# Four graph layers on one core: values and scores of the last layer from one matmul, and its first tiles placed between the third layer's last block rows

## The chip, the cores and the metric

One NeuronCore of a Trainium2 chip runs the whole kernel. The metric is the time of one execution on the device, in microseconds; the median of three runs is given. An execution has a span (first to last instruction of the profile) and some time around it.

## The reference, cut to what matters

Four residual layers on x (8 batches, 1024 nodes, 128 features), each followed by a layer norm over the features. The change touches the seam between the third (L2) and the fourth (L3).

```python
def _L0_gnn_ref(inputs, graph, W, b_lin, b):       # self-attention, scores masked by the graph
    h = jnp.einsum('bnc,cd->bnd', inputs, W) + b_lin
    ...
def _L1_gnn_ref(...):                              # graph convolution, two batch norms over b*n
    ...
def _L2_gnn_ref(x, W, adj, bias):                  # diagonal, upper and lower part of adj, own W each
    h = jnp.einsum('bjf,kfo->kbjo', x, W)
    out = jnp.einsum('ij,bjo->bio', adj_0, h[0]) + jnp.einsum('ij,bjo->bio', adj_1, h[1]) + jnp.einsum('ij,bjo->bio', adj_2, h[2])
    return out + bias[None, None, :]

def _L3_gnn_ref(h, adj_matrix, W, a):
    Wh = jnp.einsum('bnf,fo->bno', h, W)
    a1, a2 = (a[:Fout, 0], a[Fout:, 0])
    s1 = Wh @ a1
    s2 = Wh @ a2
    e = s1[:, :, None] + s2[:, None, :]
    e = jnp.where(e >= 0, e, ALPHA * e)
    e = jnp.where(adj_matrix[None] == 0, -jnp.inf, e)
    attention = jax.nn.softmax(e, axis=-1)
    return jnp.einsum('bij,bjo->bio', attention, Wh)

x = _layernorm(x + _L0_gnn_ref(...)); x = _layernorm(x + _L1_gnn_ref(...))
x = _layernorm(x + _L2_gnn_ref(...)); x = _layernorm(x + _L3_gnn_ref(...))
```

## The kernel before

Nodes are cut into NT = 8 tiles of P = 128 rows. `X` holds all batches in SBUF. Each engine has its own hand-written instruction stream, and semaphores order the streams against each other; nothing is scheduled by a tool. Within an engine the order is the order of the code.

**Third layer (L2), second group.** For batches 4 to 7, `agg(1, nb)` on TensorE makes output block row nb: 18 matmuls over the adjacency `AT` and the projected features `H` into one half of `psS[1]`. `g_stats(1, nb)` on VectorE adds it to `X` and takes the norm statistics of that block row. `x_diag(b)` on GpSimd adds the diagonal part. `g_lnexp`/`g_refine` make scale and shift; the normalization of batches 0 to 3 stands on ScalarE (L1052), that of 4 to 7 is spread by `last_norm` over ScalarE, VectorE and GpSimd during steps 3 to 6 of the last layer's batch 0. `H` shares its memory with parts of the arena that the last layer uses for `PT`, `U`, `OT` and `Y`.

**Last layer (L3).** `att_pe`, `att_act`, `att_dve` each give a `body(k)` for one batch k, in eight steps r = 0 to 7. Batch 0 is written out, batches 1 to 6 run in a loop of three turns with two bodies each, batch 7 and an eighth body for what is left are written out again. `l3(first)` is a body with only the preparation of batch 0; `prep` spreads its steps over the block rows. Per batch:
- preparation of the next batch, on TensorE: steps 0 and 2 transpose X (L363, into `psB`), ScalarE copies to `xT` (L415); step 3 multiplies each tile of `xT` with `wa`, four columns (L383), ScalarE copies to `scol` (L428); step 4 transposes the scores of the other node into `psS[1 - p]` (L331), from where the masks read them; steps 6 and 7 multiply with `w3` (L401) for the values `hN`, copied at L432. In the trace each of these matmuls is two instructions.
- tile r: VectorE masks (L565), GpSimd makes the row maxima of a pair of tiles (L814, L819) and the leaky slope's part U (L822), VectorE weights (L571), ScalarE takes the exponential (L452), and in step r + 1 TensorE transposes the tile (L302), ScalarE copies it to `PT` (L482), in its queue ahead of the next exponential. `T` has four slots: mask r waits for the transposes of tile r - 4.
- values: products of `hN` and `PT` into `psO` (L321), in steps 5 to 7 and 0 for the first half and in steps 1 to 3 of the next body for the second; L348 transposes back in steps 1 and 4; VectorE makes the output rows (L596 to L606) in steps 3 and 6; GpSimd normalizes (L832) in steps 5 and 7; SyncE stores.
- SyncE copies X of the next batch to `xs` (L707), each body's copy ahead of its two stores, which wait for the norms of that body.

## Time and profile before

| | us |
|---|---|
| median of 3 runs | 839.02 (838.56 to 840.36) |
| the profiled execution | 838.32 |
| its span | 836.3 |
| TensorE busy in the span | 759.6 (91%) |
| VectorE | 625.4 (75%) |
| ScalarE | 559.1 (67%) |
| GpSimd | 243.1 (29%) |

The last block row of the third layer ends near 573 us of the span, the last layer's masks start at 576, its loop runs from about 611, and its last batch's stores end the span. Busy shares are means over layers of different make; the chain of waits follows the end back to its causes, and a timeline row gives start, duration, engine, line and operands, then how long the engine had been idle and who released it. PE is TensorE, DVE is VectorE, ACT ScalarE, POOL GpSimd, SP SyncE.

### The profile page before, as it was taken

The page shows a single profiled execution, that of the slowest core. Times are in us where ns is not written, and L with a number is a line of the kernel's source. Part 1 is how long each engine was busy: PE and PEld are TensorE (multiplying, and loading weights), DVE is VectorE, ACT ScalarE, POOL GpSimd, SP SyncE. Part 2 cuts the span into 40 slices and gives each one's busy share as a digit, 9 for nine tenths or more (in the row PEclk, how much of TensorE's full clock was granted, in tenths as well). Part 3 has the DMA queues.
Part 4 walks back from the last instruction along what each step waited for, and adds up shares of the span by engine and source line. Part 5 has one row for each costly group of instructions (what it writes and reads, how often), then busy time and mean ns, then how long its engine had stood idle before and what let it go on. Part 6 is the DMA issues. An engine that isn't in the chain of part 4 may idle for free.

```text
span 836.3 us, 12895 instructions
## 1 busy us (share of the span) xinstructions
PE 759.6 (91%) x3498; PEld 524.6 (63%) x3498; DVE 625.4 (75%) x1630; ACT 559.1 (67%) x1179; POOL 243.1 (29%) x353
## 2 busy tenths in 40 slices
PE   5799999999999999997958898996999999899974
PEld 2566666666667668884435675685765666666542
DVE  2677777877869866775878786546988988898973
ACT  6978677776867765666729535932777777777761
POOL 0110000000000000002026522302867867867761
PEclk9999999999999999998969999998699999999998
DMA  9431011020000000000000000000001001101000
GB/s 327 160 127 50 2 51 50 0 75 0 0 0 0 1 1 0 0 1 0 0 0 1 2 1 0 26 26 0 2 26 52 27 36 38 50 13 38 26 25 25
DMA packets 22967, 26.35 MB, mean 32 GB/s; under 512 B 1168, under 2 KB 18832, under 8 KB 22928
## 3 DMA queue, kind: packets, MB, share of 16 engines
q1 hardware_dynamic: 22928, 25.90, 9.1%
q8 instruction: 16, 0.26, 0.1%
q14 instruction: 23, 0.19, 0.1%
HBM read 17.50 MB, written 4.19 MB: 26 GB/s over the span
## 4 chain that ended last, share of the span: by engine, by line
PE 36%; DVE 14%; ACT 5%; issue 5%; POOL 3%; DMA 1%; DVEq 0%; POOLq 0%; SPq 0%; ACTq 0%
PE psO L321 8%; PE psS L860 7%; PE psS L943 6%; PE psT L302 4%; PE psS L889 4%; DVE arena L565 2%; ACT H L1042 2%; PE psB L383 2%; DVE arena L596 1%; DVE arena L571 1%; ACT arena L1044 1%; ACT arena L452 1%; DVE stats L602 1%; PE psT L870 1%; POOL small L814 1%
## 5 line engine op out<-in xcount | busy, mean ns | idle before, releaser
L321 PE MATMUL psO<-arena 128*128 128x512 f32 x512 | 240.4, 596 | 0.8 <-ACT arena L493 0.8
L482 ACT COPY arena<-psT 128x512 f32<-128x512 f32 x256 | 138.3, 591 | 91.4 <-PE psT L302 91.4
L302 PE MATMUL psT<-ident,arena 128*128 128x128 f32 x1024 | 139.4, 281 | 24.3 <-ACT arena L452 23.8
L452 ACT ACTIVATE arena<-arena,negmax 128x1024 f32<-128x1024 f32 x128 | 148.8, 1162 | 12.4 <-POOL negmax L819 11.8
L302 PEld LDWEIGHTS psT<-ident,arena 128*128 128x128 f32 x1024 | 119.9, 144 | 50.0 <-ACT arena L452 24.9
L321 PEld LDWEIGHTS psO<-arena 128*128 128x128 f32 x512 | 88.7, 192 | 68.7 <-issue 68.6
L571 DVE SCALAR_TENSOR_TENSOR arena<-arena,scol 128x1024 f32<-128x1024 f32 x64 | 89.4, 1397 | 11.1 <-POOL arena L822 11.1
L822 POOL TENSOR_SCALAR arena<-arena,scol 128x1024 f32<-128x1024 f32 x64 | 78.0, 1221 | 60.6 <-DVE small L565 60.6
L551 DVE SCALAR_TENSOR_TENSOR arena<-psS,G 128x1024 f32<-128x1024 f32 x64 | 77.8, 1216 | 20.3 <-PE psS L269 18.6
L751 POOL TENSOR_SCALAR negmax<-rowmax 128x1 f32<-128x1 f32 x64 | 12.3, 193 | 260.9 <-DVE rowmax L557 260.9
L557 DVE CUSTOM_DVE_ANT_0 arena<-psS,arena 128x1024 f32<-128x1024 f32 x64 | 78.4, 1225 | 11.2 <-DVE arena L551 8.8
L565 DVE CUSTOM_DVE_ANT_0 arena<-psS,G 128x1024 f32<-128x1024 f32 x64 | 77.6, 1214 | 2.8 <-issue 2.1
L267 PE MATMUL psS<-FR 128*128 128x512 f32 x128 | 66.0, 516 | 0.0
L943 PE MATMUL psS<-H,AT 128*128 128x512 f32 x256 | 62.9, 393 | 2.9 <-issue 1.6
L860 PE MATMUL psS<-AT,FR 128*128 128x512 f32 x256 | 59.3, 389 | 0.0
L943 PEld LDWEIGHTS psS<-H,AT 128*128 128x128 f32 x256 | 47.5, 188 | 13.8 <-issue 2.2
L860 PEld LDWEIGHTS psS<-AT,FR 128*128 128x128 f32 x256 | 48.0, 188 | 9.9
L269 PE MATMUL psS<-FR 128*128 128x512 f32 x128 | 50.7, 396 | 0.0
L596 DVE SCALAR_TENSOR_TENSOR arena<-psB,rsum,X 128x128 f32<-128x128 f32 x128 | 36.0, 342 | 19.4 <-PE psB L348 19.0
L268 PE MATMUL psS<-FR 128*128 128x512 f32 x128 | 50.5, 394 | 0.0
L925 PE MATMUL psS<-wl2S,arena 128*128 128x384 f32 x128 | 44.6, 501 | 3.0 <-DVE H L1207 2.9
L832 POOL TENSOR_SCALAR arena<-arena,rstd,nbias 128x128 f32<-128x128 f32 x64 | 41.7, 662 | 17.0 <-DVE nbias L659 17.0
(159 smaller groups left out, 1159.1 us busy)
## 6 DMA issues: line engine op xcount, KB each, us to landing
arena<-xt_dram SPq DMA_DIRECT2D x8, 512.0 KB, 3.6
X<-adj_dram SPq DMA_DIRECT2D x4, 1024.0 KB, 9.8
X<-adjt_dram SPq DMA_DIRECT2D x4, 1024.0 KB, 10.9
X<-x_dram SPq DMA_DIRECT2D x8, 512.0 KB, 4.2
arena<-X SPq DMA_DIRECT2D x8, 512.0 KB, 2.9
out_dram<-arena SPq DMA_DIRECT2D x16, 256.0 KB, 2.3
...
```

The source lines that it names most:

```text
L267: nc.tensor.matmul(o, hi[:, cs], hi[:, cc], start=True, stop=False)
L302: tr = nc.tensor.transpose(psT[half][:, m * P:(m + 1) * P], T[:, tile % 4, blk * P:(blk + 1) * P], ident[:])
L321: mm = nc.tensor.matmul(psO[:], hN[:, q, m, :], PT[:, hq, m, :], start=(m == 0), stop=(m == NT - 1))
L452: nc.scalar.activation(T[:, r % 4, :], T[:, r % 4, :], ACT.Exp, bias=negmax[:, i:i + 1], scale=-1.0 if L == 3 else 1.0, accum_out=sums[:, ...
L482: nc.scalar.copy(PT[:, hq, half * HT:(half + 1) * HT, j * P:(j + 1) * P], v4(psT[half][:])).then_inc(A["pt_done"], 1)
L551: nc.vector.scalar_tensor_tensor(U[:, r % 2, :], psS[r % 2][:], 0.0, G[:, r, :], EQ, ALU.max).then_inc(A["zero_done"], 1)
L557: nc.vector.tensor_tensor_reduce(t_now, psS[r % 2][:], U[:, r % 2, :], 1.0 / (DOWN * DOWN), -3e38, ALU.subtract, ALU.max, rowmax[:, i:i + ...
L565: nc.vector.tensor_tensor_reduce(t_now, psS[p][:], G[:, r, :], 1.0, CLAMP, ALU.add, ALU.min, small[:, 0, r:r + 1]).then_inc(A["mask_done"], 1)
L571: nc.vector.scalar_tensor_tensor(T[:, rl % 4, :], T[:, rl % 4, :], scol[:, q, rl, 0:1], U[:, rl % 2, :], ALU.add, ALU.min).then_inc(A["w_d ...
L822: nc.gpsimd.tensor_scalar(U[:, r % 2, :], T[:, r % 4, :], 0.2, scol[:, k.p, r, 1:2], ALU.mult, ALU.add).then_inc(A3["u_ok"], 1)
L860: mm = nc.tensor.matmul(psS[p][:, q * HN:(q + 1) * HN], FR[:, p, part, m * P:(m + 1) * P], AT[:, m, q * HN:(q + 1) * HN], start=(m == 0 an ...
L943: mm = nc.tensor.matmul(a_bank(i), a_blk, H[:, 2 * part + kind, m, :], start=(j + part == 0), stop=(j == len(terms) - 1 and part == 1))
```

## The change

Weights and score vectors lie side by side in `w3a` (128 + 4 columns), so one matmul per tile gives values and scores. Tiles 6 and 7 go into `psB` in step 3, tiles 0 to 2 and 3 to 5 into the two halves of `psS[1 - p]` in step 4; ScalarE copies 264, 396 and 396 columns to `hN`, whose rows are now 132 wide, and `scol` is a view of it. The transposes of the scores move from step 4 to step 6. The arena grows by 1 KB, `U` lies in a part of `H` that is not read after block row 3. The preparation of batch 0 moves to block rows 0 to 3, the first step of body 0 behind block row 5. VectorE masks tiles 0 to 3 of batch 0 between the statistics of block rows 4 to 7, and ScalarE takes their exponentials ahead of body 0. `last_norm` goes one step later. The norms of batches 0 to 3 move to GpSimd, around the last `x_diag`s. SyncE loads X two batches ahead.

```diff
-        w0, w3 = sb("w0", [P, C]), sb("w3", [P, C])
+        w0, w3a = sb("w0", [P, C]), sb("w3a", [P, WS])
+        w3, wa = w3a[:, 0:C], w3a[:, C:WS]
...
-        REG = {0: attention_regions(8, 12, 20, 36, 44, 76, 80), 3: attention_regions(56, 60, 68, 32, 0, 40, 44)}
+        REG = {0: attention_regions(8, 12, C, 20, 36, 44, 16, 76, 80), 3: attention_regions(56, 60, WS, 68.25, 16, 0, 24, 40, 44)}
+        scol = REG[3][1][:, :, :, C:WS]
...
-            for t in {3: (0, 1), 4: (2, 3), 5: (4, 5), 6: (6, 7)}.get(r, ()):
+            for t in {4: (0, 1), 5: (2, 3), 6: (4, 5), 7: (6, 7)}.get(r, ()):
...
-                    if L == 3 and r == 4 and k.nxt:
-
-                        pe.wait_ge(A["s_ok"], b + 2)
-                        if k.prev:
-                            pe.wait_ge(A["mask_done"], b * NT)
-                        for t in range(NT):
-                            tr = nc.tensor.transpose(psS[1 - p][:, t * P:(t + 1) * P],
-                                                     scol[:, 1 - p, t, 2:3].broadcast_to([P, P]), ident[:])
-                        tr.then_inc(A["sb_ps"], 1)
+                    if L == 3 and k.nxt:
+                        def values_and_scores(bank, tiles):
+                            for j, t in enumerate(tiles):
+                                mm = nc.tensor.matmul(bank[:, j * WS:(j + 1) * WS], xT[:, t * P:(t + 1) * P], w3a[:],
+                                                      start=True, stop=True)
+                            mm.then_inc(A["hn_ps"], 1)
+
+                        if r == 3:
+                            pe.wait_ge(A["xt_ok"], b * 2 + 4)
+                            values_and_scores(psB, (6, 7))
+                        if r == 4:
+                            if k.prev:
+                                pe.wait_ge(A["mask_done"], b * NT)
+                            for h in range(2):
+                                values_and_scores(psS[1 - p][:, h * HN:(h + 1) * HN], range(3 * h, 3 * h + 3))
+                        if r == 6:
+
+                            pe.wait_ge(A["hn_ok"], b * 3 + 6)
+                            for t in range(NT):
+                                tr = nc.tensor.transpose(psS[1 - p][:, t * P:(t + 1) * P],
+                                                         scol[:, 1 - p, t, 2:3].broadcast_to([P, P]), ident[:])
+                            tr.then_inc(A["sb_ps"], 1)
...
-                            pe.wait_ge(h32_ok if L == 0 else A["s_ok"], b * 2 + 4 if L == 0 else b + 2)
+                            pe.wait_ge(h32_ok if L == 0 else A["hn_ok"], b * 2 + 4 if L == 0 else b * 3 + 4)
...
-                            if k.cur:
-                                pe.wait_ge(A["hn_ok"], b * 2 + 2)
...
-                    if L == 3 and r == 3:
-
-                        pe.wait_ge(A["xt_ok"], b * 2 + 4)
-                        for t in range(NT):
-                            mm = nc.tensor.matmul(psB[:, t * 4:t * 4 + 4], xT[:, t * P:(t + 1) * P], wa[:],
-                                                  start=True, stop=True)
-                        mm.then_inc(A["s_ps"], 1)
-                    if r in (6, 7):
-                        if L == 0:
-                            pe.wait_ge(h32_ok, b * 2 + 4)
+                    if L == 0 and r in (6, 7):
+                        pe.wait_ge(h32_ok, b * 2 + 4)
                         if r == 7:
                             pe.wait_ge(A["hn_ok"], b * 2 + 3)
                         elif k.prev:
                             pe.wait_ge(A["y0_ok"], b * 2)
-                        else:
-                            pe.wait_ge(h32_ok if L == 0 else A["s_ok"], b * 2 + 4 if L == 0 else b + 2)
                         for t in range(HT):
                             tt = (r - 6) * HT + t
-                            o, xt = psB[:, t * P:(t + 1) * P], xT[:, tt * P:(tt + 1) * P]
-                            if L == 0:
-                                mm = nc.tensor.transpose(o, xt, ident[:])
-                            else:
-                                mm = nc.tensor.matmul(o, xt, w3[:], start=True, stop=True)
+                            mm = nc.tensor.transpose(psB[:, t * P:(t + 1) * P], xT[:, tt * P:(tt + 1) * P], ident[:])
                         mm.then_inc(A["hn_ps"], 1)
+                    if L == 3 and r == NT - 1 and k.prev:
+                        pe.wait_ge(A["y0_ok"], b * 2)
...
-                if L == 3 and r == 3:
-                    act.wait_ge(A["s_ps"], b + 2)
-                    nc.scalar.copy(scol[:, 1 - p, :, :].rearrange("p t k -> p (t k)"),
-                                   psB[:, 0:NT * 4]).then_inc(A["s_ok"], 1)
-                if r in (6, 7):
+                if L == 3:
+                    for r_at, bank, tiles in ((3, psB[:], (6, NT)), (4, psS[1 - p][:, 0:HN], (0, 3)),
+                                              (4, psS[1 - p][:, HN:N], (3, 6))):
+                        if r == r_at:
+                            t0, t1 = tiles
+                            act.wait_ge(A["hn_ps"], b * 3 + {6: 4, 0: 5, 3: 6}[t0])
+                            nc.scalar.copy(hN[:, 1 - p, t0:t1, :],
+                                           bank[:, 0:(t1 - t0) * WS].rearrange("p (t c) -> p t c", c=WS)).then_inc(
+                                               A["hn_ok"], 1)
+                if L == 0 and r in (6, 7):
                     act.wait_ge(A["hn_ps"], b * 2 + r - 3)
                     nc.scalar.activation(hN[:, 1 - p, (r - 6) * HT:(r - 5) * HT, :], v4(psB[:]), ACT.Copy,
-                                         scale=1.0 / DOWN if L == 0 else 1.0).then_inc(A["hn_ok"], 1)
+                                         scale=1.0 / DOWN).then_inc(A["hn_ok"], 1)
...
+            def l3_load(b, q):
+                sp.dma_start(xs[:, q].rearrange("p t c -> p (t c)"), xall(b)).then_inc(A3["x_in"][q], 16)
+
+            def l3(k, load):
+                if load:
                     if k.index is None:
                         sp.wait_ge(e_x4, 4)
                     else:
-                        sp.wait_ge(e_x, k.b + 2)
-                    if k.prev:
-                        sp.wait_ge(A3["xt_ps"], k.b * 2)
+                        sp.wait_ge(e_x, 3) if k.index == 0 else sp.wait_ge(e_x4, 4)
+                    sp.wait_ge(A3["xt_ps"], k.b * 2 + 2)
                     alone(sp)
-                    sp.dma_start(xs[:, 1 - k.p].rearrange("p t c -> p (t c)"), xall(k.b + 1)).then_inc(
-                        A3["x_in"][1 - k.p], 16)
+                    l3_load(k.b + 2, k.p)
                 if k.prev:
 
                     for h in range(2):
...
                         sp.dma_start(outv[:, bass.ds((k.b - 1) * NT + h * HT, HT), :], REG[3][6][:, h]).then_inc(
                             A3["out_ok"][h], 16)
 
-            for_batches(sp, B, l3)
+            for b in range(2):
+                sp.wait_ge(e_x, b + 1)
+                l3_load(b, b)
+            l3(Batch(0, 0, 0, B), True)
+            with sp.Fori(0, (B - 4) // 2) as i:
+                l3(Batch(i * 2 + 1, i, 1, B), True)
+                l3(Batch(i * 2 + 2, i + 1, 0, B), True)
+            for b in range(B - 3, B + 1):
+                l3(Batch(b, b // 2, b % 2, B), b < B - 2)
...
-            for b in range(4, B):
-                x_diag(b)
+            pool.wait_ge(a_nw, 1)
+            for b in range(4):
+                alone(pool)
+                for t in range(NT):
+                    i = b * NT + t
+                    n = norm_pool(X[:, b, t, :], rstdg[:, 0, i:i + 1], nbiasg[:, 0, i:i + 1])
+                n.then_inc(e_x, 1)
+                if b < 2:
+                    x_diag(4 + 2 * b)
+                    x_diag(5 + 2 * b)
 
             _, _, T, U, _, _, Y = REG[3]
 
-            def norm_pool(x, scale, bias):
-                return nc.gpsimd.tensor_scalar(x, x, scale, bias, ALU.mult, ALU.add)
+            pool.wait_ge(a_ps, NT + 4)
...
-            l3, first = att_pe(pe, 3, A3), Batch(-1, -1, 1, B)
-            prep = {3: (0,), 4: (1, 2), 5: (3,), 6: (4, 5), 7: (6, 7)}
+            l3, first, zeroth = att_pe(pe, 3, A3), Batch(-1, -1, 1, B), Batch(0, 0, 0, B)
+            prep = {0: (0,), 1: (1, 2), 2: (3, 4, 5), 3: (6, 7)}
             for nb in range(NT):
                 agg(1, nb)
                 l3(first, prep.get(nb, ()))
+                if nb == 5:
+                    l3(zeroth, (0,))
             pe.wait_ge(a_y, 2 * NT)
-            batches(pe, B, l3)
+            l3(zeroth, range(1, NT))
+            later_batches(pe, B, l3)
...
-            act.wait_ge(a_nw, 1)
-            alone(act)
-            for b in range(4):
-                for t in range(NT):
-                    i = b * NT + t
-                    n = norm_act(X[:, b, t, :], rstdg[:, 0, i:i + 1], nbiasg[:, 0, i:i + 1])
-                n.then_inc(e_x, 1)
-
-            l3, first = att_act(act, 3, A3), Batch(-1, -1, 1, B)
+            l3, exponentials = att_act(act, 3, A3)
             act.wait_ge(rb_ok, B)
-            l3(first)
-            g_lnexp(1)
-
-            def l3_and_norm(k):
-                for r in range(NT):
-                    l3(k, (r,))
-                    if k.index == 0:
-                        last_norm(act, norm_act, 2, r, e_x4)
-
-            batches(act, B, l3_and_norm)
+            l3(Batch(-1, -1, 1, B))
+            for r in range(HT):
+                if r == HT - 1:
+                    g_lnexp(1)
+                exponentials(0, 0, r)
+            for r in range(NT):
+                l3(Batch(0, 0, 0, B), (r,), r >= HT)
+                last_norm(act, norm_act, 2, r, e_x4)
+            later_batches(act, B, l3)
...
-            for nb in range(NT):
-                g_stats(1, nb)
...
-            def l3_and_norm(k):
-                for r in range(NT):
-                    l3(k, (r,))
-                    if k.index == 0 and r == 1:
-                        g_refine(1)
-                    if k.index == 0:
-                        for q in range(2):
-                            last_norm(dve, norm_dve, q, r, e_x4)
-                    if k.index is None and r == 0:
-                        dve.wait_ge(e_x4, 4)
-
-            batches(dve, B, l3_and_norm)
+            for nb in range(HT):
+                g_stats(1, nb)
+            for r in range(NT):
+                if r < HT:
+                    g_stats(1, HT + r)
+                l3(Batch(0, 0, 0, B), (r,))
+                if r == HT:
+                    g_refine(1)
+                for q in range(2):
+                    last_norm(dve, norm_dve, q, r, e_x4)
+
+            def l3_later(k):
+                l3(k, range(2))
+                if k.index is None:
+                    dve.wait_ge(e_x4, 4)
+                l3(k, range(2, NT))
+
+            later_batches(dve, B, l3_later)
```

TensorE at the last four block rows (`psS<-H,AT` and `psS<-H,agHL` are a block row; `psB<-ident,arena` transposes X). Before:

```order
L943 MATMUL psS<-H,AT 128x512 x8
L363 MATMUL psB<-ident,arena 128x128 x4
L943 MATMUL psS<-H,AT 128x512 x6
L943 MATMUL psS<-H,agHL 128x512 x2
L943 MATMUL psS<-H,AT 128x512 x10
L363 MATMUL psB<-ident,arena 128x128 x4
L943 MATMUL psS<-H,AT 128x512 x4
L943 MATMUL psS<-H,agHL 128x512 x2
L943 MATMUL psS<-H,AT 128x512 x12
L383 MATMUL psB<-wa,arena 128x4 x8
L943 MATMUL psS<-H,AT 128x512 x2
L943 MATMUL psS<-H,agHL 128x512 x2
```

After, the rows from block row 2's matmuls on:

```order
L975 MATMUL psS<-H,AT 128x512 x6
L336 MATMUL psB<-w3a,arena 128x132 x2
L336 MATMUL psS<-w3a,arena 128x132 x6
L975 MATMUL psS<-H,AT 128x512 x8
L975 MATMUL psS<-H,agHL 128x512 x2
L975 MATMUL psS<-H,AT 128x512 x8
L352 MATMUL psS<-ident,arena 128x128 x8
L975 MATMUL psS<-H,AT 128x512 x6
L975 MATMUL psS<-H,agHL 128x512 x2
```

Values and scores of batch 0 are complete before block row 4, where they reached past block row 7 before.

VectorE at the last two block rows (`X<-psS,X`, BN_STATS and BN_AGGR are the statistics, `arena,small<-psS,G` is a mask, `SCALAR_TENSOR_TENSOR` the weighting). Before:

```order
L1217 TENSOR_TENSOR X<-psS,X 128x4x128
L1221 BN_STATS bnst<-X 128x6 x4
L1225 BN_AGGR mvg<-bnst 128x2 x4
L1217 TENSOR_TENSOR X<-psS,X 128x4x128
L1221 BN_STATS bnst<-X 128x6 x4
L1225 BN_AGGR mvg<-bnst 128x2 x4
L565 ISA arena,small<-psS,G 128x1024
L565 ISA small 128x1
L565 ISA arena,small<-psS,G 128x1024
```

After:

```order
L1243 TENSOR_TENSOR X<-psS,X 128x4x128
L1247 BN_STATS bnst<-X 128x6 x4
L1251 BN_AGGR mvg<-bnst 128x2 x4
L578 ISA arena,small<-psS,G 128x1024
L578 ISA small 128x1
L584 SCALAR_TENSOR_TENSOR arena<-arena 128x1024
L1243 TENSOR_TENSOR X<-psS,X 128x4x128
L1247 BN_STATS bnst<-X 128x6 x4
L1251 BN_AGGR mvg<-bnst 128x2 x4
L578 ISA arena,small<-psS,G 128x1024
L578 ISA small 128x1
```

A mask and a weighting now stand behind each of these statistics, one block row at a time.

## Rows read from the trace of the kernel before

**Rows 1.** The page's chain of waits, shares of the span by line

```profile
PE psO L321 8%; PE psS L860 7%; PE psS L943 6%; PE psT L302 4%; PE psS L889 4%; DVE arena L565 2%; ACT H L1042 2%; PE psB L383 2%; DVE arena L596 1%; DVE arena L571 1%; ACT arena L1044 1%; ACT arena L452 1%; DVE stats L602 1%; PE psT L870 1%; POOL small L814 1%
```

**Rows 2.** Windows: length, busy us of PE, PEld, DVE, ACT, POOL, clock, DMA, GB/s

```profile
611.57:640.81 29.24, 27.79 (x154) 18.93 (x153) 25.53 (x60) 21.97 (x44) 20.82 (x28) 1.00 0.11 37
640.81:671.34 30.53, 27.74 (x154) 18.88 (x153) 27.27 (x60) 22.30 (x44) 21.97 (x29) 1.00 0.11 35
671.34:700.52 29.18, 27.73 (x154) 18.88 (x153) 25.32 (x60) 21.69 (x43) 20.82 (x28) 1.00 0.10 36
700.52:730.42 29.90, 27.73 (x154) 18.88 (x153) 26.88 (x60) 22.17 (x44) 21.96 (x29) 1.00 0.10 35
```

**Rows 3.** Timeline of ScalarE through one batch of the loop

```profile
699.00 1.15 ACT L452 ACTIVATE arena<-arena,negmax 128x1024 f32<-128x1024 f32 x1
...
716.30 1.08 ACT L482 COPY arena<-psT 128x512 f32<-128x512 f32 x2 [0.82 <-PE psT L302]
...
721.61 1.15 ACT L452 ACTIVATE arena<-arena,negmax 128x1024 f32<-128x1024 f32 x1 [1.21 <-POOL negmax L819]
...
728.32 1.15 ACT L452 ACTIVATE arena<-arena,negmax 128x1024 f32<-128x1024 f32 x1
```

**Rows 4.** Timeline of TensorE in the loop

```profile
670.85 0.65 PE L363 MATMUL psB<-ident,arena 128*128 128x128 f32 x4 [1.04 <-DMA arena<-X]
...
703.97 0.60 PE L348 MATMUL psB<-ident,arena 128*128 128x128 f32 x4
...
710.89 1.84 PE L383 MATMUL psB<-wa,arena 128*128 128x4 f32 x16
...
721.28 1.05 PE L401 MATMUL psB<-w,arena 128*128 128x128 f32 x8
```

**Rows 5.** Timeline of VectorE in the same batch

```profile
705.03 1.13 DVE L596 SCALAR_TENSOR_TENSOR arena<-psB,rsum,X 128x128 f32<-128x128 f32 x4 [0.54 <-PE psB L348]
...
718.24 1.23 DVE L565 CUSTOM_DVE_ANT_0 arena<-psS,G 128x1024 f32<-128x1024 f32 x1
...
722.19 1.22 DVE L565 CUSTOM_DVE_ANT_0 arena<-psS,G 128x1024 f32<-128x1024 f32 x1 [0.65 <-issue]
```

**Rows 6.** Timeline of GpSimd in the same batch

```profile
719.68 1.04 POOL L814 TENSOR_TENSOR small<-small,scol 128x2 f32<-128x2 f32 x1 [1.62 <-DVE small L565]
...
722.59 2.78 POOL L832 TENSOR_SCALAR arena<-arena,rstd,nbias 128x128 f32<-128x128 f32 x4
...
726.85 1.36 POOL L819 TENSOR_SCALAR negmax<-small 128x1 f32<-128x1 f32 x2 [0.21 <-POOL small L814]
```

**Rows 7.** Timeline of ScalarE, exponentials 4 and 7 of batch 0, 0 of batch 1

```profile
596.74 1.15 ACT L452 ACTIVATE arena<-arena,negmax 128x1024 f32<-128x1024 f32 x1
...
606.69 1.17 ACT L452 ACTIVATE arena<-arena,negmax 128x1024 f32<-128x1024 f32 x1
...
610.18 1.17 ACT L452 ACTIVATE arena<-arena,negmax 128x1024 f32<-128x1024 f32 x1
```

**Rows 8.** Timeline of GpSimd at the change of layers

```profile
577.43 1.12 POOL L822 TENSOR_SCALAR arena<-arena,scol 128x1024 f32<-128x1024 f32 x1 [38.61 <-DVE small L565]
```

**Rows 9.** Timeline of VectorE, last block row's add, first mask

```profile
573.65 0.69 DVE L1217 TENSOR_TENSOR X<-psS,X 128x512 f32<-128x512 f32 x1 [2.75 <-PE psS L943]
...
575.98 1.22 DVE L565 CUSTOM_DVE_ANT_0 arena<-psS,G 128x1024 f32<-128x1024 f32 x1
```

**Rows 10.** Timeline of TensorE in batch 0

```profile
585.46 1.97 PE L302 MATMUL psT<-ident,arena 128*128 128x128 f32 x8 [1.81 <-ACT arena L452]
...
591.00 3.41 PE L383 MATMUL psB<-wa,arena 128*128 128x4 f32 x16
...
599.54 1.88 PE L321 MATMUL psO<-arena 128*128 128x512 f32 x4
```

**Rows 11.** Windows of batch 0, columns as in rows 2

```profile
591.00:598.00 7.00, 6.92 (x33) 6.52 (x32) 7.00 (x14) 5.01 (x11) 6.02 (x9) 0.50 0.00 1
598.00:601.00 3.00, 2.97 (x12) 2.08 (x12) 3.00 (x6) 2.56 (x5) 2.23 (x5) 0.79 0.00 0
```

46 lines of the change are left out of this document (25 added, 21 removed).

## The prediction

> **What bounds the kernel now.** I read the chain of waits by line first, then the windows by batch, then each engine's timeline through one batch and through the change of layers. The chain puts most of its weight on lines of TensorE and names psB L383, the score matmuls, for 2% of the span, some 17 us [rows 1]. Read alone, that would price the merged matmuls as a pure gain. The windows warn against it: in the attention loop of the last layer the periods, edged by the starts of tile 0's transposes, are 29.24, 30.53, 29.18 and 29.90 us; TensorE is busy for 27.7 to 27.8 of each whatever the period, VectorE for 25.3 to 27.3 [rows 2]. Two engines nearly full and a third, GpSimd, between them: the cycle has to be followed.
>
> In the batch whose first exponential starts at 699.00 [rows 3] it goes like this. The exponential frees tile 0's transposes, which start at 700.52 (a window edge). TensorE then does transposes, six value products and, at 703.97, the back transposes L348 [rows 4]. VectorE has waited 0.54 for these and starts its output rows at 705.03; from there it has no gap until the last mask, L565 at 718.24 [rows 5]. GpSimd takes over at 719.68: row maxima, U, four norms (2.78), the next U and the next maxima, L819 at 726.85 for 1.36 [rows 6]. ScalarE starts the next batch's first exponential at 728.32 [rows 3]: 29.32 after 699.00. Score matmuls (710.89), the transposed scores behind them and the value matmuls (721.28) [rows 4] lie beside the VectorE and GpSimd part of this ring, not in it. A faster TensorE shortens only the piece from exponential to back transposes.
>
> **The change, part by part.**
>
> *Merged matmuls.* Per batch, 16 instructions of 4 columns (1.84) and 16 of 128 (2 x 1.05) [rows 4] become 16 of 132, about 2 x 0.92 end to end, so TensorE has some 1.7 us less to do per batch. Steps 3 and 4 of a batch lose 0.7 (1.70 + 0.87 become 0.46 + 1.37); step 6 swaps 0.89 of values for 0.87 of transposed scores; step 7 loses 0.89. Tile 4's transposes then come about 1.1 earlier, and a later wait grows by as much: the exponential at 721.61 waits for GpSimd's maxima [rows 3], which come from VectorE's mask at 718.24. Step 7's 0.89 lies ahead of the next batch's step 0, but its first exponential waits for L819, which ends at 728.2 [rows 6]. Value on the path: 0. What hides it: VectorE's 13.2 us without a gap and GpSimd's 8.6.
>
> *The copies on ScalarE.* Two 512-column copies and one of 32 become 264 + 396 + 396 columns. The two of 396, about 0.8 together by their share of the 1.08 that two of 512 take, land where ScalarE idles 0.82 ahead of 716.30 [rows 3]: 0, and up to 0.8 per batch if that idle time is gone.
>
> *Transposed scores in step 6 rather than 4.* A new wait for the next batch's first mask. VectorE asks for it at 722.19 [rows 5]. By the above, TensorE ends them near 721.0. Queued behind that mask is the weighting of the batch's last tile, and for it waits the last exponential. Slack about 0.3 to 1.0 us, and another 0.6 before the first exponential of the next batch feels it: 0.
>
> *X loaded two batches ahead.* SyncE now issues a load a batch before its use, not behind the two output stores. The stalls that it ends: 1.04 at 670.85 [rows 4]; 0.72 in the fourth window against the third (29.90 - 29.18) [rows 2]; and 0.13 in each of three batches, where the transposes start 1.52 after the exponential (699.00 to 700.52) rather than the 1.39 of the first (610.18 [rows 7] to 611.57). Sum 1.04 + 0.72 + 0.39 = 2.15. VectorE's idle 0.54 at 705.03 [rows 5] is time in which it waits for just this, so the whole sum counts. **-2.15**.
>
> *Norms of batches 0 to 3 go to GpSimd.* It is idle for 38.61 us before 577.43 [rows 8]; 32 norms at up to 0.69 (2.78 for four [rows 6]) are 22 us. Sixteen of them stand ahead of the last two residual additions, for which the statistics of the second group wait: at 0.69 these end near 543, 1 us past the first block row, whose bank is next wanted at 545.5. 0.
>
> *First four tiles between the block rows.* The block rows cost TensorE the same; the small jobs among them grow by 0.6. VectorE's order sets what can be done early: mask r stands behind the statistics of block row 4 + r. Masks come at about 563.7, 567.7, 572.3 and 577.0 (the last block's statistics take 2.3, as 573.65 to 575.98 [rows 9]). Exponential 0 follows at 571 and 1 at 574.7, but 2 needs the maxima pair made after mask 3 (580.4), and 3 needs its U and weighting, behind the Ln/Exp of the norms: 582.9, ending 584.1. ScalarE's first copies of transposes stand behind all four in its queue, so TensorE does one tile and idles until 585.2. It is at half clock there: eight transposes 1.97 [rows 10] against 0.87. Then tile 1 by 587.3, four transposes of X 588.4, tile 2 590.3, values 591.2, tile 3 593.2; the copy of its second half frees exponential 4 at about **593.8**, where it is now at 596.74 [rows 7]: 2.9 ahead. From 4 on: norms now also in step 7 (0.87) and the two 396-column copies put exponential 5 at 597.7 and 6 at 600.7. Transposed scores, at full clock by then, end at 602.5; the next batch's first mask starts at 602.65, the last weighting ends at 605.0, exponential 7 starts at 605.1 (now 606.69 [rows 7]), the mask of its tile 1 ends at 606.2, GpSimd's maxima take 2.2 from there (as 719.4 to 721.6 in the loop [rows 3, 5]), and the next batch's first exponential starts at **608.5** instead of 610.18 [rows 7]. **-1.7**. So 1.2 of the 2.9 goes back into waiting for the moved transposed scores.
>
> Sum: -2.15 - 1.7 = -3.85. The last batch and its tail keep their order: 0. The profiled execution took 838.32 (span 836.3, 2.0 around it), which gives 834.5; the median of the runs shown, 839.02, stands 0.7 above it, so the forecast is **835.2**.
>
> **The clock, a rule against the row.** TensorE's granted clock is 0.50 (1.2 GHz) from 591 to 598 with the engine busy 6.92 of 7.00 us, and 0.79 in the next three [rows 11]; before, it had idled between transposes. The value products start only at 599.54 [rows 10], so in that stretch it rose after score matmuls (3.41 of half-clock work from 591.00 [rows 10]) and transposes. I assume the same after 585.2. The Trainium skill, "TensorE: Matmul & The Clock Gate", Part 4 (PE-mode transpose), says that transposes do not count as activity that brings the full clock; by it the stretch from 585 to 593, nearly all transposes, would not raise the clock here. Its outcome is the second rival.
>
> **Rivals.**
> 1. *TensorE is the ring after all*: its 1.7 us less per batch comes through. For it: busy 27.7 of 29.2 [rows 2]. Against: it waits in steps 5 to 7 already, and the ring above closes without them. If half came through in six batches: 6 x 0.85 = 5.1 more, 830.1. Chance 0.07.
> 2. *Slower: cold TensorE holds the transposed scores of batch 0.* At half clock from tile 3 on, the twelve merged matmuls take 12 x 0.213 = 2.6 (3.41 for 16 [rows 10]), value products 3.44 instead of 1.72, transposes 1.97, scores 1.91. Transposed scores then end at 608.5, not 602.5; mask, weighting, exponential 7 and the next batch's first exponential all move by 6.0, to 614.5, 4.3 later than now. With the loads' -2.15 that is +2.2: 841.2. It turns into a loss once the transposed scores end past 606.5. For it: the idle time from 576 to 585 and the rule above. Against: TensorE is busy without a break from 585.2. Chance 0.06.
> 3. *The early tiles bring nothing*: ScalarE's queue or port conflicts of GpSimd with VectorE eat 1.7. Only the loads pay: 836.9. Chance 0.15.
> 4. *The gain doesn't add up to anything*: the moved transposed scores or the 396-column copies come late in every batch by 0.3 to 0.6 (the slack above was 0.3 in the tighter parity), which cancels the loads' part: 838 to 839.5. Chance 0.12.
>
> **How the numbers follow.** Forecast as worked out, 833.7 to 836.3: 0.60. A measurement of this kernel can tell about 0.2% from no change, 1.7 us: faster means below 837.3. Faster: 0.60 + 0.07 + 0.12 of rival 3 = 0.79; same: 0.03 of rival 3 and 0.11 of rival 4 = 0.14; slower: 0.07. The range leaves out rival 2 and half of 1 and takes in rival 3 and part of 4: 831.8 to 838.0.
>
> **What would show it.** In the profile after: the loop's periods all within 29.0 to 29.3 with no DMA wait before L383's transposes (loads right); TensorE's busy time per batch down by about 1.7 with its idle time up by as much, mostly before the transposes of tiles 4 and 6 (merge worth 0); the masks of tiles 0 to 3 between the last statistics, but the fourth exponential only near 583; a VectorE wait of about 3 us at the second batch's first mask, ended by the transposed scores; the second batch's first exponential 1.7 earlier. Wrong would be: periods of 28.5 or less (rival 1), a clock of 0.50 past 597 (rival 2), or a wait of the masks for transposed scores inside the loop (rival 4).

## The result, and the profile after

The kernel after takes **833.47 us** (median; 833.02 to 835.21), against 840.84 for the kernel before in the same comparison: ratio 0.9924, interval 0.991 to 0.9939. The forecast was 835.2, a change of -3.85 us; the measured change is -7.4 by the medians and -6.4 by the ratio. The profiled execution took 833.68, with a span of 831.9 (before 838.32 and 836.3).

The first part of the page after, busy times:

```profile
span 831.9 us, 12623 instructions
...
PE 747.3 (90%) x3370; PEld 507.7 (61%) x3370; DVE 622.3 (75%) x1630; ACT 547.1 (66%) x1147; POOL 257.2 (31%) x385
```

Two of its groups of instructions: busy time and mean ns, then the idle time ahead of them and who ended it. TensorE now waits mostly ahead of the tiles' transposes, for ScalarE's exponentials, and those wait for GpSimd's row maxima. Both lines serve the first layer too, and one wait each at the change of layers (18.08 and 9.16 us, shown below) is in these sums:

```profile
L465 ACT ACTIVATE arena<-arena,negmax 128x1024 f32<-128x1024 f32 x128 | 148.6, 1161 | 44.5 <-POOL negmax L851 37.9
L310 PE MATMUL psT<-ident,arena 128*128 128x128 f32 x1024 | 137.4, 278 | 36.8 <-ACT arena L465 26.0
```

The four loop periods that answer to [rows 2], again edged by the starts of tile 0's transposes (length, busy us of PE, PEld, DVE, ACT, POOL, clock, DMA share, GB/s):

```profile
609.02:638.13 29.11, 26.35 (x137) 17.01 (x136) 26.30 (x60) 21.88 (x44) 21.44 (x29) 1.00 0.12 39
638.13:667.72 29.59, 26.46 (x136) 17.03 (x137) 26.43 (x60) 22.09 (x44) 21.56 (x29) 1.00 0.11 37
667.72:696.72 29.00, 26.28 (x136) 17.02 (x136) 26.20 (x60) 21.79 (x44) 21.32 (x29) 1.00 0.11 36
696.72:726.00 29.28, 26.36 (x136) 17.02 (x136) 26.36 (x60) 22.02 (x44) 21.49 (x29) 1.00 0.11 36
```

30.53 and 29.90 have become 29.59 and 29.28; the two that were short before stay within 0.2. TensorE's busy time is 1.3 to 1.5 us less in each, and the short periods did not shrink by that.

TensorE's timeline in one of these batches (start, duration, engine, line, operands, count, then idle time and who ended it):

```profile
667.72 1.09 PE L310 MATMUL psT<-ident,arena 128*128 128x128 f32 x8 [0.43 <-ACT arena L465]
...
679.51 1.52 PE L336 MATMUL psS<-w3a,arena 128*128 128x132 f32 x12
680.86 0.60 PE L370 MATMUL psB<-ident,arena 128*128 128x128 f32 x4
681.82 1.09 PE L310 MATMUL psT<-ident,arena 128*128 128x128 f32 x8 [0.35 <-ACT arena L465]
...
687.49 1.04 PE L352 MATMUL psS<-ident,arena 128*128 128x128 f32 x8
690.14 1.09 PE L310 MATMUL psT<-ident,arena 128*128 128x128 f32 x8 [1.61 <-ACT arena L465]
```

No row of the loop waits for a load of X any more. Most of the saved time has gone into the 1.61 ahead of tile 6's transposes, where the kernel before waits 0.55:

```profile
693.70 1.09 PE L302 MATMUL psT<-ident,arena 128*128 128x128 f32 x8 [0.55 <-ACT arena L452]
```

The change of layers, TensorE in batch 0 of the last layer, to be read beside [rows 10]:

```profile
586.11 1.94 PE L310 MATMUL psT<-ident,arena 128*128 128x128 f32 x8 [9.16 <-ACT arena L495]
587.84 1.06 PE L383 MATMUL psB<-ident,arena 128*128 128x128 f32 x4
588.70 1.91 PE L310 MATMUL psT<-ident,arena 128*128 128x128 f32 x8
590.40 1.09 PE L336 MATMUL psB<-w3a,arena 128*128 128x132 f32 x4
591.28 1.36 PE L310 MATMUL psT<-ident,arena 128*128 128x128 f32 x8
592.48 1.52 PE L336 MATMUL psS<-w3a,arena 128*128 128x132 f32 x12
```

ScalarE's exponentials there, those of tiles 0, 3, 4 and 7 and the first of the next batch, beside [rows 7]:

```profile
571.52 1.15 ACT L465 ACTIVATE arena<-arena,negmax 128x1024 f32<-128x1024 f32 x1 [18.08 <-POOL negmax L851]
...
583.77 1.15 ACT L465 ACTIVATE arena<-arena,negmax 128x1024 f32<-128x1024 f32 x1 [1.55 <-DVE arena L584]
593.21 1.16 ACT L465 ACTIVATE arena<-arena,negmax 128x1024 f32<-128x1024 f32 x1
...
604.50 1.15 ACT L465 ACTIVATE arena<-arena,negmax 128x1024 f32<-128x1024 f32 x1 [1.10 <-DVE arena L584]
607.73 1.15 ACT L465 ACTIVATE arena<-arena,negmax 128x1024 f32<-128x1024 f32 x1
```

And the wait that the forecast named, VectorE's at the second batch's first mask, for the moved transposed scores:

```profile
602.03 1.23 DVE L578 CUSTOM_DVE_ANT_0 arena<-psS,G 128x1024 f32<-128x1024 f32 x1 [2.61 <-PE psS L352]
```

**Where the time went.** I cut each trace at the start of the second group's first block row (in before 536.98, in after 537.66), at the first exponential of batch 1 and of batch 7, and at the end. In us:

| kernel | block rows to batch 1 | six periods, batch 1 to 7 | batch 7 to the end |
|---|---|---|---|
| before | 73.20 | 177.10 | 49.02 |
| after | 70.07 (-3.13) | 175.18 (-1.92) | 48.99 |

With the 0.68 by which the block rows start later these make -4.40, the difference of the spans (they are read to 0.1, so the last column is good to 0.05).

The 0.68 hides a third gain, which lies ahead of the table's first column. From the first block row of the third layer's first group to that of its second it is 66.20 us in the kernel before (470.78 to 536.98) and 64.43 in the kernel after (473.23 to 537.66). In the kernel before, VectorE's first product for the norms of batches 0 to 3 (`newtg`) runs beside GpSimd's first `x_diag` and takes 1.90 us; the two end within 0.04 of each other. VectorE's share of the projected features queues behind it, and TensorE waits 1.95 for that:

```profile
518.76 2.35 POOL L782 TENSOR_TENSOR X<-X,arena 128x1024 f32<-128x1024 f32 x1 [7.94 <-ACT arena L1044]
519.25 1.90 DVE L651 TENSOR_TENSOR newtg<-newtg 128x32 f32<-128x32 f32 x1
522.53 13.14 PE L925 MATMUL psS<-wl2S,arena 128*128 128x384 f32 x40 [1.95 <-DVE H L1207]
```

In the kernel after, GpSimd is still waiting for those norms, the same product takes 0.19, and the wait is 0.24:

```profile
521.64 0.19 DVE L664 TENSOR_TENSOR newtg<-newtg 128x32 f32<-128x32 f32 x1
523.21 13.14 PE L957 MATMUL psS<-wl2S,arena 128*128 128x384 f32 x40 [0.24 <-DVE H L1233]
```

The three traces with the old order have 66.15 to 66.20 us there and 1.90 or 1.91 for the product, the eleven with the new one 64.41 to 64.46 and 0.19; no run tests it alone. So the change gave 3.13 + 1.92 + 1.77 = 6.8 us between the two profiled executions, and the start of the third layer's block rows (470.78 and 473.23, behind the same code) took 2.45 back. Over all traces that start falls between 470.78 and 475.95; the cause of that spread is open.

The six periods went from 29.11, 29.56, 30.15, 29.32, 29.77, 29.19 to 29.11, 29.51, 29.10, 29.24, 29.09, 29.13. The "seam" below is the first column, "the periods" are the second.

### The profile page after: what moved, and what is told of

It is laid out like the page before. It is cut to its first block, busy times and chain, and to the rows that moved or that the text cites. A ratio compares the mean times of both kernels' runs of the same rounds, so it can differ in the third digit from the quotient of the medians.

```text
span 831.9 us, 12623 instructions
## 1 busy us (share of the span) xinstructions
PE 747.3 (90%) x3370; PEld 507.7 (61%) x3370; DVE 622.3 (75%) x1630; ACT 547.1 (66%) x1147; POOL 257.2 (31%) x385
## 4 chain that ended last, share of the span: by engine, by line
PE 23%; DVE 20%; issue 10%; ACT 5%; POOL 5%; DVEq 0%; POOLq 0%; ACTq 0%
PE psS L892 7%; PE psS L975 5%; DVE arena L578 4%; DVE arena L584 4%; PE psS L921 4%; DVE arena L609 2%; ACT H L1077 2%; PE psO L329 2%; DVE stats L615 2%; POOL arena L864 1%; POOL small L846 1%; POOL arena L854 1%; ACT arena L1079 1%; PE psT L902 1%; POOL negmax L851 1%
## 5 line engine op out<-in xcount | busy, mean ns | idle before, releaser
L310 PE MATMUL psT<-ident,arena 128*128 128x128 f32 x1024 | 137.4, 278 | 36.8 <-ACT arena L465 26.0
L310 PEld LDWEIGHTS psT<-ident,arena 128*128 128x128 f32 x1024 | 117.1, 142 | 69.7 <-issue 43.1
L584 DVE SCALAR_TENSOR_TENSOR arena<-arena 128x1024 f32<-128x1024 f32 x64 | 89.3, 1395 | 10.9 <-POOL arena L854 10.9
L854 POOL TENSOR_SCALAR arena<-arena 128x1024 f32<-128x1024 f32 x64 | 79.1, 1238 | 40.2 <-DVE small L578 40.2
L275 PE MATMUL psS<-FR 128*128 128x512 f32 x128 | 66.7, 521 | 0.4 <-DVE rowmax L570 0.4
L277 PE MATMUL psS<-FR 128*128 128x512 f32 x128 | 51.5, 402 | 0.0
L276 PE MATMUL psS<-FR 128*128 128x512 f32 x128 | 51.0, 399 | 0.0
```

Source lines behind the costliest of these rows:

```text
L275: nc.tensor.matmul(o, hi[:, cs], hi[:, cc], start=True, stop=False)
L310: tr = nc.tensor.transpose(psT[half][:, m * P:(m + 1) * P], T[:, tile % 4, blk * P:(blk + 1) * P], ident[:])
L584: nc.vector.scalar_tensor_tensor(T[:, rl % 4, :], T[:, rl % 4, :], scol[:, q, rl, 0:1], U[:, rl % 2, :], ALU.add, ALU.min).then_inc(A["w_d ...
L854: nc.gpsimd.tensor_scalar(U[:, r % 2, :], T[:, r % 4, :], 0.2, scol[:, k.p, r, 1:2], ALU.mult, ALU.add).then_inc(A3["u_ok"], 1)
```

## The experiments

The ratio is to the kernel before in the comparison of that run.

| run | median, us | ratio to before | seam | sum of periods |
|---|---|---|---|---|
| before + loads | 837.65 | 0.9956 (0.9941 to 0.9971) | 73.35 | 175.05 |
| after, late loads | 835.17 | 0.9936 (0.9918 to 0.9955) | 70.02 | 177.86 |
| after, split | 837.38 | 0.9956 (0.9942 to 0.997) | 71.36 | 177.62 |
| after, late tiles | 836.58 | 0.9949 (0.9934 to 0.9964) | 73.74 | 175.1 |
| copies between | 830.36 | 0.9883 (0.9859 to 0.9906) | 66.89 | 175.15 |
| scores in step 5 | 833.05 | 0.9911 (0.9893 to 0.993) | 68.34 | 176.5 |
| short norms | 830.19 | 0.9878 (0.9857 to 0.9899) | 69.84 | 171.78 |
| split, step 5 | 836.46 | 0.9946 (0.993 to 0.9962) | 70.20 | 177.77 |
| warm TensorE | 832.84 | 0.9892 (0.9871 to 0.9912) | 67.66 | 175.25 |
| seam | 829.94 | 0.9865 (0.9846 to 0.9884) | 65.84 | 175.27 |
| norms later | 827.8 | 0.9839 (0.9822 to 0.9857) | 65.44 | 172.15 |

### The loads of X: alone, and taken back

Before, with only this:

```diff
...
-            def l3(k):
-                if k.nxt:
+            def l3(k, load):
+                if load:
...
-                    sp.dma_start(xs[:, 1 - k.p].rearrange("p t c -> p (t c)"), xall(k.b + 1)).then_inc(
-                        A3["x_in"][1 - k.p], 16)
+                    l3_load(k.b + 2, k.p)
...
```

> The kernel before with one part of the change: X is loaded two batches ahead on SyncE. Theory of the prediction (a ring over GpSimd, ScalarE, TensorE and VectorE, in which a late load sat between the exponential and tile 0's transposes): the DMA waits of 1.04 and 0.66 us vanish, all periods of the loop lie within 29.0 to 29.4, and the time falls by 2.15 us (1.9 to 2.3). Rival, that the load's wait only stood in for another one: under 0.5 us. Rival, that the loads carry most of the change's gain: 4 us or more.

The kernel after with the opposite edit:

> The changed kernel with the loads one batch ahead again, as before. Theory: the DMA wait comes back in every second or so batch with the prices it had before, 2 to 2.5 us over the changed kernel; TensorE is ready earlier, so the wait may read longer than 1.04, but the exponential from which it is counted has not moved. Rival, TensorE as the bound: its earlier arrival turns the wait into a larger loss, 0.7 more in each of six batches, 5 us or more over the changed kernel.

Alone the loads gave 2.05 us of periods (29.1, 29.46, 29.09, 29.21, 29.08, 29.11), taken back they cost 2.68 (30.14, 29.56, 30.06, 29.27, 29.65, 29.18). The seam moved by 0.15 and 0.05. So the loads are the whole of the loop's gain, and alone their size is the forecast's 2.15 within 0.1. The medians moved otherwise than expected: 3.15 for the loads alone (840.80 to 837.65), and only some 1.0 (by the ratios) to 1.7 (by the medians) for taking them back. In both of these traces the last batch is 1.3 shorter than in before and after, for the reason in the last section, and that accounts for it.

### The matmul of 132 columns split again

```diff
-                                mm = nc.tensor.matmul(bank[:, j * WS:(j + 1) * WS], xT[:, t * P:(t + 1) * P], w3a[:],
+                                nc.tensor.matmul(bank[:, j * WS:j * WS + C], xT[:, t * P:(t + 1) * P], w3[:],
+                                                 start=True, stop=True)
+                                mm = nc.tensor.matmul(bank[:, j * WS + C:(j + 1) * WS], xT[:, t * P:(t + 1) * P], wa[:],
...
```

> The changed kernel with the 132-column matmul split again into one of 128 and one of 4 columns, at the same places: 16 instructions more per batch, 1.7 us more of TensorE (0.4 in step 3, 1.3 in step 4). Theory (merged matmuls are off the ring): the same time as the changed kernel within 0.5 us in the loop, because the wait of tile 6's transposes for the maxima, 1.6 us, shrinks by as much; batch 0 may lose up to 1 us, since there the transposed scores end a wait of VectorE. Rival, the merge pays: 1.7 us in each of six batches comes back, plus batch 0, 8 to 12 us slower than the changed kernel.

It cost 2.44 us over six periods, 0.41 each, and 1.3 at the seam: neither the 0.5 at most in the loop nor the rival's 8 to 12. VectorE had a wait that the kernel after lacks, for the transposed scores, and I took that for the cause:

```profile
692.49 1.22 DVE L580 CUSTOM_DVE_ANT_0 arena<-psS,G 128x1024 f32<-128x1024 f32 x1 [0.56 <-PE psS L354]
```

To test it, the same with the transposed scores one step earlier:

```diff
-                        if r == 6:
+                        if r == 5:
```

> The kernel after, with the 132-column matmul split again into 128 and 4 columns, and the transposed scores back one body part earlier (5 instead of 6). In the run with the split alone each loop period grew by 0.41 us (29.6 instead of 29.15), and VectorE's first mask waited for the transposed scores. Theory A: the split costs only because it makes the transposed scores late; put one part earlier they are in time, and the periods go back to 29.1 to 29.2 (two of them perhaps 29.5 and 29.3, as in the kernel after). Since the split fills TensorE's idle time, its clock does not drop as it did in the run with the transposed scores in part 5 alone (periods of 30.09 and 29.72 there). Theory B: TensorE's total work has become the limit; then the periods stay at 29.5 to 29.7 wherever the transposed scores stand. Time by A 832 to 834 us, by B 836 to 838.

Theory A, mine, fell: the wait for the transposed scores is gone, and the periods are 29.64, 29.66, 29.63, 29.66, 29.62, 29.56. TensorE and VectorE in that run:

```profile
668.27 1.09 PE L310 MATMUL psT<-ident,arena 128*128 128x128 f32 x8 [0.42 <-ACT arena L467]
...
682.86 0.28 PE L338 MATMUL psS<-w3a,arena 128*128 128x4 f32 x2
683.00 0.64 PE L372 MATMUL psB<-ident,arena 128*128 128x128 f32 x4
```

```profile
683.93 1.13 DVE L611 SCALAR_TENSOR_TENSOR arena<-psB,rsum,X 128x128 f32<-128x128 f32 x4 [0.45 <-PE psB L372]
```

From tile 0's transposes to the back transposes of step 4 TensorE has no gap: 14.73 us here, 13.14 in the kernel after (667.72 to 680.86), 13.86 before (671.34 to 685.20). VectorE reaches its output rows 0.45 before the 14.73 are over, so the limit is near 14.3. Beyond it TensorE is in the ring, and everything behind those output rows is late: the split's first run has the same 0.45 at 686.09. Theory B was right about these 14 us, though not about TensorE's whole load, since it idles behind them. By these rows the 1.7 us saved was worth nothing against the old order (slack of 0.4 there, and its VectorE did not wait at that place); but the change moved the value matmuls of steps 6 and 7 into these 14 us as well, and without the merge they would not have fitted.

### The masks of the first four tiles back behind the block rows

```diff
-            for r in range(HT):
-                if r == HT - 1:
-                    g_lnexp(1)
-                exponentials(0, 0, r)
+            g_lnexp(1)
...
-            for nb in range(HT):
+            for nb in range(NT):
                 g_stats(1, nb)
             for r in range(NT):
-                if r < HT:
-                    g_stats(1, HT + r)
```

> The changed kernel with all statistics of the third layer ahead of the first mask, and the exponentials of tiles 0 to 3 in their steps, as before; preparation, loads, merge stay. Theory: the masks start at about 577 again, the second batch's first exponential comes 2.5 to 3 us later than the 607.7 of the changed kernel (it stood at 610.2 before), and the time rises by as much. Rival, that the early preparation (values and scores ahead of block row 4) and not the early tiles brings that: under 1 us slower.

The seam grew by 3.67 us to 73.74, half a us over the kernel before, and the periods did not move; 2.5 to 3 was expected. So the early tiles are worth 3.7, of which the other edits at the seam take back 0.5.

### ScalarE's copies of tiles 0 and 1 between the exponentials

```diff
-            for r in range(HT):
+            exponentials(0, 0, 0)
+            exponentials(0, 0, 1)
+            for r in range(NT):
...
-                exponentials(0, 0, r)
-            for r in range(NT):
-                l3(Batch(0, 0, 0, B), (r,), r >= HT)
+                l3(Batch(0, 0, 0, B), (r,), r >= 2)
```

> The changed kernel with one change of ScalarE's order at the seam: only the exponentials of tiles 0 and 1 stand ahead of body 0; those of tiles 2 and 3 come in their steps again, behind the copies of the transposes of tiles 0 and 1. Theory (TensorE idles 9.2 us after tile 0 because its copies are queued behind four exponentials): the copies of tile 0 move from 585.4 to about 577.3, TensorE's long wait ends, mask 5 (588.2, released by tile 1's transposes) moves to VectorE's own pace near 586, and the next batch's first exponential comes about 2 us earlier, 1 to 2.5 us off the changed kernel's time. Rival: VectorE's wait for the transposed scores at 602.0 swallows it or the weightings set the pace, under 0.5 us.

The queue wait behind 586.11 was real: the seam shortened by 3.18 us, more than the 1 to 2.5 expected. Exponential 4 came at 589.84, 51.74 us after the block rows' start instead of 55.55. But part of the 9.2 us only moved; TensorE idles in several pieces and is at half clock again after the largest:

```profile
591.13 1.09 PE L310 MATMUL psT<-ident,arena 128*128 128x128 f32 x8 [2.61 <-ACT arena L465]
592.06 3.53 PE L329 MATMUL psO<-arena 128*128 128x512 f32 x4
```

### The transposed scores in step 5

```diff
-                        if r == 6:
+                        if r == 5:
```

> The changed kernel with the transposes of the scores in step 5 instead of 6. Theory (step 6 makes VectorE wait 2.6 us at the second batch's first mask, and the loop has 1.6 us of TensorE's idle time two steps later): that wait falls below 0.5 us, the second batch's first exponential comes 1.0 us earlier (0.7 to 1.3), the loop's periods stay between 29.0 and 29.3 (mean of the changed kernel 29.2). Time 1 us under the changed kernel. Rival: pushing tile 5's transposes back by 0.9 in every batch shows in the loop, 0.3 or more per batch, 1 us or more slower.

At the seam it gave 1.73 us: VectorE's 2.61 at 602.03 was on the path. In the loop two periods grew (the second to 30.09 from 29.51, the fifth to 29.72 from 29.09), and the median is only 0.4 under that of the kernel after. With the transposed scores gone from behind tile 5's value products, TensorE's idle time at tile 6 became 2.04 to 2.06 us in one piece in all six loop batches. In two of them, those of the grown periods, its clock fell:

```profile
660.41 1.51 PE L310 MATMUL psT<-ident,arena 128*128 128x128 f32 x8 [2.06 <-ACT arena L465]
661.72 3.19 PE L329 MATMUL psO<-arena 128*128 128x512 f32 x4
```

```profile
659.50:664.00 4.50, 3.59 (x11) 2.32 (x12) 3.64 (x6) 3.09 (x6) 4.50 (x7) 0.66 0.00 1
```

In the other four it held, as in the batch after that one, behind a wait of 2.04 (the clock is the third number from the right):

```profile
689.50:694.00 4.50, 3.63 (x20) 2.34 (x21) 3.31 (x6) 2.86 (x7) 4.29 (x8) 1.00 0.07 21
```

Four value products take 1.88 at the full clock. In the kernel after the same place idles for 1.61 or 1.62 and the clock holds in all six.

### GpSimd's norms shortened

```diff
-                        for t in range(HT):
+                        for t in range(1 if h else HT):
```

> The changed kernel with three of the four tile norms of every batch's second half left out on GpSimd (that part of the output stays unnormalized). Theory (GpSimd's norms lie in the ring between the maxima of the last pair and the next batch's U): the waits for U and for the first maxima go (0.5 at the first exponential of a batch), TensorE has then no wait before tile 0's transposes, and the period falls by 0.4 to 0.9 us, 3 to 6 us in all, plus up to 1 us at the very end of the kernel. Rival (TensorE or VectorE alone is the bound and GpSimd only follows): periods of 29.1 as before.

This kernel leaves three of the four tile norms of every batch's second half out, so its output is not the right one. It gave 3.4 us over six periods: GpSimd's norms stand in the ring, as the forecast drew it.

### The kernel before once more

> The kernel before once more, for a second profile of it. Theory: the loop's periods repeat within 0.05 us but for the two DMA waits, which may fall into other batches; what differs between two executions is the stretch ahead of the last layer, by up to 3 us, with TensorE's clock. Rival: the DMA waits are longer in a usual execution than in the profiled one, by 1 us or more in all.

Its periods repeat within 0.03 (29.12, 29.58, 30.14, 29.32, 29.78, 29.20) and its seam is 73.40, but its block rows start at 541.76, 4.8 us later than in the profiled execution shown, and it took 844.23 in all. The spread of the kernel before lies ahead of the third layer's block rows (they start at 475.60 here, at 470.78 there), and the profiled execution shown was among its fastest. The last layer and its seam account for 5.05 us of the 6.4 to 7.4 between the medians, and the 1.77 between the two groups of block rows, which repeats here (66.17), for the rest: 6.8.

### TensorE kept busy through its long wait

```diff
-            l3(zeroth, range(1, NT))
+            l3(zeroth, (1,))
+            for i in range(38):
+                nc.tensor.matmul(psO[:], AT[:, 0, 0:P], AT[:, 0, 0:HN], start=True, stop=True)
+            l3(zeroth, range(2, NT))
```

> The kernel after, with 38 matmuls of 512 columns that write a bank nobody reads, put behind the transposes of tile 0 in the first batch of the last layer: some 8.6 us of work in the 9.2 us in which TensorE waits there. The result does not change. Theory A: TensorE comes out of the wait at the full clock, the transposes of tile 1 take 1.0 us instead of 1.9, the values 0.9 instead of 1.4 and tile 3's second half frees exponential 4 earlier: the fourth exponential (593.21 in the kernel after) comes 1.5 to 2.5 us earlier against the start of the first block row, and the first exponential of the next batch 0.5 to 1.5 us earlier. Time 832 to 833 us. Theory B: the transposed scores and the masks after them decide, not the early tiles: 0. Theory C: the added matmuls themselves end late (they run at the half clock for their first part) and hold tile 1: up to 3 us slower.

```profile
578.36 8.90 PE L1003 MATMUL psO<-AT 128*128 128x512 f32 x38
587.78 1.07 PE L310 MATMUL psT<-ident,arena 128*128 128x128 f32 x8 [0.52 <-ACT arena L495]
```

Its clock is full from before the wait to the end of the batch, where the kernel after has 0.50 from 586 to 591:

```profile
573.00:607.00 34.00, 29.60 (x160) 22.12 (x159) 29.82 (x64) 23.66 (x48) 22.12 (x30) 1.00 0.00 1
```

With nothing taken away, only 8.9 us of work added, the fourth exponential came 2.4 us earlier against the block rows (53.15 instead of 55.55) and the seam is 2.41 shorter, more than the 0.5 to 1.5 expected: nothing behind it gave any back. Its ratio, 0.9892, stands 0.0032 under that of the kernel after, some 2.7 us, but the intervals touch; the price is the trace's.

### Copies between, with batch 0's transposed scores earlier, and with GpSimd's norms behind the maxima

To the copies between, this was added for the first of two runs:

```diff
-                        if r == 6:
+                        if r == (5 if k.index == 0 else 6):
```

> The kernel in which ScalarE's copies of tiles 0 and 1 stand between the exponentials (830.36 us, first exponential of the second batch 66.9 us after the first block row), and in addition the transposed scores of the first batch alone in body part 5 instead of 6. In the kernel after the same move of the transposed scores gave 1.7 us at the change of layers and cost about as much in the loop, where a clock drop came with it. Theory: moved for the first batch alone it gives 1.0 us (0.5 to 1.7) more, the interval goes from 66.9 to about 65.9, and the loop periods stay at 29.1, 29.5, 29.1, 29.2, 29.1, 29.1: 829.0 to 829.8 us. Rival: VectorE's wait for the back transposes grows by as much, 0: 830.4.

The seam shortened by 1.05 and the periods stayed; the two medians (830.36 and 829.94) are too close to tell apart, so the price is the trace's. For the second run, on GpSimd (whose bodies are then written out, not tested apart):

```diff
+                    if r == 1 and k.b >= 2:
+                        halves.append((1, k.b * 2 - 2))
+                    if k.prev and r == 5:
+                        halves.append((0, k.b * 2 - 1))
+                    if r == 7 and k.index == B:
+                        halves.append((1, k.b * 2))
...
```

> As the kernel of the run beside it (copies between the exponentials, transposed scores of the first batch in part 5), and in addition the four norms of each batch's second half taken by GpSimd in part 1 of the next body instead of part 7 of its own, behind the maxima that the next batch's first exponential waits for. GpSimd's norms (2.78 us for four) stand in the ring: with three of four left out the periods fell by 0.65 us each (28.46). Theory A: moved behind the maxima they leave the ring, and the periods are 28.3 to 28.7; 7 batches by 0.6 is some 3.5 to 4 us: 825 to 827 us. Rival B: they come between the maxima and the U of the second tile pair and delay those by as much: periods unchanged or up to 1 us longer, 829 to 833 us.

The periods are 28.48, 29.06, 28.63, 28.81, 28.65, 28.52, 3.1 less in sum, and the median 827.8: theory A, with 0.52 per period instead of 0.6, and 0.8 us above its range in the time. In its GpSimd timeline the norms (L869) now follow the maxima and U, where nobody on the ring waits for them:

```profile
702.07 1.04 POOL L846 TENSOR_TENSOR small<-small,arena 128x2 f32<-128x2 f32 x1 [0.37 <-DVE small L578]
703.32 0.57 POOL L851 TENSOR_SCALAR negmax<-small 128x1 f32<-128x1 f32 x2 [0.21 <-POOL small L846]
703.87 1.13 POOL L854 TENSOR_SCALAR arena<-arena 128x1024 f32<-128x1024 f32 x1
704.97 2.71 POOL L869 TENSOR_SCALAR arena<-arena,rstd,nbias 128x128 f32<-128x128 f32 x4
```

It is the fastest kernel of the study, 1.6% under before (0.9839, 0.9822 to 0.9857), and it computes what the kernel after does. The busy TensorE of the run before it was not tried together with it.

## Why the prediction came out as it did

*Merged matmuls, 0*: right in the periods, incomplete as a reason. "Off the ring" holds only while the stretch from tile 0's transposes to the back transposes of step 4 stays under some 14.3 us; the split put it at 14.7. The text named VectorE's 13.2 and GpSimd's 8.6 as the cover and never measured the cover on TensorE's side of the ring. From start to start these matmuls do take 1.7 less per batch (0.45 + 1.35 for 1.70 + 0.89 + 0.89), but TensorE's busy time in the windows fell by 1.3 to 1.5. The idle time went to tile 6 (0.55 to 1.61) and not, as the text had it, to tile 4 as well (0.63 to 0.35). Rival 1 fell: no period is 28.5.

*ScalarE's copies, 0*: the two of 396 columns took 0.86 at 681.59, no period grew. Right, and not tested alone.

*Transposed scores in step 6, 0 in the loop*: right. No first mask of a loop batch waits for them.

*Loads, -2.15*: right, -1.92 with everything and -2.05 alone. One period, 29.51, stays above the 29.0 to 29.3 named; it was 29.56 before, and the cause is open.

*Norms of batches 0 to 3 on GpSimd, 0*: **a step that missed**. The cost is 0: the sixteen ahead of the last additions took 6.95 us, 0.43 each and not 0.69, so these were done at 539.50, well ahead of the 543 feared. But the term had no line for what the move took away. With it GpSimd's first `x_diag` no longer runs beside VectorE's `newtg` product (1.90 us before, 0.19 after), and the stretch to the second group's block rows is 1.77 us shorter. The text looked only at what the norms would run into, and not at what the old order cost.

*First four tiles, -1.7*: **the other step that missed**. The seam gained 3.13, and 3.67 with only the masks put back. The direction and the chain were as drawn: masks at 564.16, 568.25, 572.80 and 577.26 (forecast 563.7 to 577.0), the third exponential at 580.50, TensorE released at 586.11, a wait of 2.61 for the transposed scores. The size failed between TensorE's release and exponential 4: 7.1 us (586.11 to 593.21), where the forecast took 8.6 (585.2 to 593.8). Two things were wrong in that term, about 0.8 us each. It laid the cold groups end to end by the durations in the rows (2.1 for tile 1, 1.1 for the transposes of X, 1.9 for tile 2), but in a pipeline the next group starts before the last one's end: from start to start they took 1.73, 0.86 and 1.70. And it held tile 3 at half clock (2.0), after the 0.50 that the kernel before shows from 591 to 598 [rows 11], while the clock was already rising there: 1.20 to the next start. The windows of the kernel after:

```profile
586.00:591.00 5.00, 4.89 (x23) 4.92 (x24) 2.80 (x6) 3.15 (x6) 1.10 (x2) 0.50 0.00 0
591.00:593.00 2.00, 2.00 (x16) 2.00 (x15) 2.00 (x6) 1.36 (x4) 2.00 (x4) 0.77 0.00 0
593.00:598.00 5.00, 3.81 (x21) 2.31 (x20) 5.00 (x8) 5.00 (x12) 4.24 (x6) 1.00 0.00 2
```

Half clock (1.2 GHz) up to 591, the full 2.4 GHz from 593 on. Against the start of the block rows exponential 4 came 1.3 us earlier than forecast (55.55 for 56.8), and the next batch's first exponential 1.4 earlier (70.07 for 71.5): what was gained arrived whole. That the clock is a term of this sum of its own, the run with TensorE kept busy shows.

*The clock, a rule against the row*: before that rise TensorE had done, from 586.11 to 591.28 without a gap, the transposes of tiles 1 and 2, four of X and four merged matmuls. The Trainium skill, "TensorE: Matmul & The Clock Gate", Part 4 (PE-mode transpose), says that transposes of that mode don't count as activity that brings the full clock. This trace speaks against leaning on that here: the clock rose after a stretch in which only the four merged matmuls, 0.9 us, were anything else. No run here had transposes alone. Rival 2, built on it, wanted the transposed scores to end at 608.5; they ended at 601.84.

*Tail, 0*: right in the two profiles (49.02 and 48.99), by luck, as the last section shows: the clock fell in both.

In the sum: 834.5 for the profiled execution, -1.4 at the seam, +0.2 in the loop, -1.8 between the two groups of block rows, +2.5 for the later start of the first group's, -0.2 outside the span, is 833.8; it took 833.68. The forecast's range, 831.8 to 838.0, holds the median of 833.47, but in part by luck. The forecast change of 3.85 was little more than half of the 6.8 that the traces show. The 3 us it missed were partly made up by its starting point, 839.02, which lay 1.8 under the median that the kernel before has in the comparison; counted from 840.84 the same change gives 837.0.
